# Grouped expert blocks of 128 rows instead of 112 in a decoder layer

**Trace summary.** The page is one execution under the profiler, slowest core; times in us unless marked ns, Lnnn a source line. Parts: engine busy times, 40 slices in busy tenths (PEclk is TensorE's granted clock), DMA queues, the critical chain, the costliest instruction groups (busy, mean ns, idle before and its releaser), DMA issues.

```text
span 324.8 us, 8404 instructions
## 1 busy us (share of the span) xinstructions
PE 278.3 (86%) x2958; PEld 208.5 (64%) x2958; DVE 217.7 (67%) x585; ACT 178.9 (55%) x392; POOL 117.5 (36%) x168
## 2 busy tenths in 40 slices
PE   4573897899899999999999988599999999988781
PEld 4341755666667767767767756366767777977671
DVE  5503773664795895894895897627785555599984
ACT  1431747467767867858858856544445655431330
POOL 8431152032252253253153784500010000288772
PEclk9785799999999999999999997969999999999998
DMA  7538510088394393394370413211123121123211
GB/s 252 193 70 325 165 30 3 6 269 196 70 329 76 71 329 73 78 343 137 111 191 2 131 49 94 67 31 58 45 70 102 47 69 44 44 60 87 58 44 44
DMA packets 26556, 36.23 MB, mean 112 GB/s; under 512 B 3474, under 2 KB 22162, under 8 KB 26514
## 3 DMA queue, kind: packets, MB, share of 16 engines
q1 hardware_dynamic: 25106, 32.71, 34.3%
q0 software_dynamic: 1152, 2.75, 2.9%
q10 hardware_dynamic: 256, 0.23, 0.2%
HBM read 20.36 MB, written 10.67 MB: 96 GB/s over the span
## 4 chain that ended last, share of the span: by engine, by line
PE 44%; issue 21%; DVE 20%; POOL 9%; ACT 3%; DMA 1%; POOLq 0%; SPq 0%; DVEq 0%; ACTq 0%
DVE mx L1054 6%; PE pa L489 5%; PE ppv L611 4%; PE pu L588 4%; PE ps L624 4%; PE pu L719 3%; PE pa L561 2%; PE pa L509 2%; POOL grouped L1386 2%; DVE wex_l L1286 2%; PE pa L527 2%; PE pu L766 2%; PE pa L538 2%; PE pa L516 2%; PE pd L786 2%
## 5 line engine op out<-in xcount | busy, mean ns | idle before, releaser
L1054 DVE TENSOR_REDUCE mx<-pu 112x1 f32<-112x375 f32 x112 | 56.4, 540 | 7.4 <-PE pu L588 7.1
L882 ACT ACTIVATE pr<-ps 125x448 f32<-125x448 f32 x96 | 47.5, 543 | 9.3 <-PE ps L624 6.9
L588 PE MATMUL pu<-kp,qp 128*112 128x375 f16 x112 | 33.3, 346 | 6.7 <-DVE mx L1054 4.7
L624 PE MATMUL ps<-qp,kp 128*125 128x224 f16 x192 | 32.1, 280 | 1.0 <-ACT pr L882 0.7
L1326 POOL TENSOR_SCALAR kf<-kf 128x512 f32<-128x512 f32 x16 | 16.7, 1045 | 33.8 <-ACT kf L833 33.3
L624 PEld LDWEIGHTS ps<-qp,kp 128*125 128x125 f16 x192 | 20.8, 141 | 10.1 <-ACT pr L882 4.9
L588 PEld LDWEIGHTS pu<-kp,qp 128*112 128x112 f16 x112 | 13.6, 129 | 21.0 <-DVE mx L1054 14.9
L1374 POOL TENSOR_TENSOR hd_l<-hd,hd_h 128x224 f16<-128x224 f32 x16 | 10.3, 654 | 44.8 <-ACT hd_h L925 44.5
L611 PE MATMUL ppv<-pr,vx 125*17 125x112 f32 x768 | 26.1, 264 | 0.0
L1346 POOL TENSOR_TENSOR kc_l<-kc,kc_h 128x750 f16<-128x750 f32 x8 | 12.5, 1558 | 33.5 <-ACT kc_h L826 33.4
L489 PE MATMUL pa<-x_both_in,wqk 128*128 128x112 f32 x128 | 18.4, 306 | 4.4 <-DMA wqk<-in_w_q 4.4
(11 more groups left out here) (218 smaller groups left out, 713.1 us busy)
## 6 DMA issues: line engine op xcount, KB each, us to landing
wex<-in_w_experts SPq DMA_DIRECT2D x8, 768.0 KB, 6.9
grouped<-zero SPq DMA_DIRECT2D x9, 672.0 KB, 9.5
vx<-in_ctx_rows SPq DMA_DIRECT2D x8, 408.0 KB, 3.3
kc<-in_ctx_cols SPq DMA_DIRECT2D x8, 375.0 KB, 8.4
kp<-kc_h SPq DMA_DIRECT2D x64, 46.9 KB, 4.5
xb<-grouped SPq DMA_DIRECT2D x19, 112.0 KB, 2.0
grouped<-ys SPq DMA_DIRECT2D x19, 112.0 KB, 1.8
x_both_in<-in_x_both SPq DMA_DIRECT2D x8, 240.0 KB, 9.2
```

Of the source, the lines that this page charges most:

```text
L588: nc.tensor.matmul(max_banks(b)[h % 2][0:T, 0:S2], qp[:, p, h // 2, h % 2], kp[:, p, h // 2], start=True, stop=True).then_inc(max_mm.sem, 1)
L624: mm = nc.tensor.matmul(psc[u % 2][0:CH, n * 2 * T:(n + 1) * 2 * T], kp[:, p, 2 * q + n, c * CH:(c + 1) * CH], qp[:, p, 2 * q + n].rearran ...
L882: nc.scalar.activation(pr[:, u % NP], psc[u % 2][0:CH, 0:4 * T], ACT.Exp, scale=1.0 / 16.0).then_inc(p_ready.sem, 1)
L1054: nc.vector.tensor_reduce(mx[:, h:h + 1], max_banks(b)[h % 2][0:T, 0:S2], AX_X, ALU.max).then_inc(max_ready.sem, 1)
```

**Starting point.**

| | before |
|---|---|
| median of three runs | 327.97 us (327.38 to 329.82) |
| the profiled execution, its own time | 326.48 us |
| its span in the trace | 324.8 us |
| TensorE matmuls busy | 278.3 us, 86% of the span |
| TensorE weight loads busy | 208.5 us, 64% |
| VectorE busy | 217.7 us, 67% |
| ScalarE busy | 178.9 us, 55% |
| GpSimd busy | 117.5 us, 36% |
| read of a block, issue to landing (19 of them, 112 KB) | 2.0 us |
| write of a block (19, 112 KB) | 1.8 us |
| fill of a region (9, 672 KB) | 9.5 us |

**Task.**

```python
logits = jnp.einsum('nh,eh->ne', xt, router_w)
probs = jax.nn.softmax(logits, axis=-1)
scores, expert_idx = jax.lax.top_k(probs, TOP_K)      # TOP_K = 2, E = 8
scores = scores / jnp.sum(scores, axis=-1, keepdims=True)
gate = jnp.zeros((N, E)).at[jnp.arange(N)[:, None], expert_idx].add(scores)
h = jnp.einsum('nh,ehd->end', xt, up_proj)            # up_proj (8, 256, 512)
hidden = jax.nn.silu(h[..., :D]) * h[..., D:]
out_e = jnp.einsum('end,edh->enh', hidden, down_proj) # down_proj (8, 256, 256)
out = jnp.einsum('ne,enh->nh', gate, out_e)
```

**Change tried.** The height of a grouped block was T = 112, the length of a sequence; it is now ROWS = 128, all partitions. A region has 6 x 128 = 768 rows instead of 672, and the number of blocks falls from 19 to 18. Tiles of the S steps get 128 rows or 2 x 128 columns. One S.turn_x, S.up, S.turn and S.down are taken from the list of steps near its end, where the block steps are the last before the dense experts. Tables of region and block starts follow.

```diff
+ROWS = 128
+PARTS = -(-SORTED * T // ROWS)
+REGION = PARTS * ROWS
+BLOCKS = (2 * SORTED * T + E * (ROWS - 1)) // ROWS
...
-    S.down S.up S.down S.turn B.values2 B.values3 S.turn_x B.unit8 B.unit9 S.down S.turn S.turn_x S.up S.up B.unit10
-    B.unit11 S.turn S.down B.values4 B.values5 S.turn S.down V U U S.down V U U U B.gather H H U C.route6
+    S.down S.up S.down S.turn B.values2 B.values3 S.turn_x B.unit8 B.unit9 S.down S.turn S.up B.unit10
+    B.unit11 S.turn S.down B.values4 B.values5 S.down V U U V U U U B.gather H H U C.route6
...
             def fill(e):
-                sp.dma_start(grouped[e * REGION:(e + 1) * REGION].rearrange("(n t) d -> t n d", t=T),
-                             zero[:].unsqueeze(1).to_broadcast([T, SORTED, D])).then_inc(zeroed, 16)
+                sp.dma_start(grouped[e * REGION:(e + 1) * REGION].rearrange("(n t) d -> t n d", t=ROWS),
+                             zero[:].unsqueeze(1).to_broadcast([ROWS, PARTS, D])).then_inc(zeroed, 16)
...
-                sp.dma_start(xb[:, j % NX_S], grouped[bass.ds(at, T)]).then_inc(block_in[j % NX_S], 16)
+                sp.dma_start(xb[:, j % NX_S], grouped[bass.ds(at, ROWS)]).then_inc(block_in[j % NX_S], 16)
...
                 for k in range(KT):
-                    mm = nc.tensor.transpose(pa[0][:, k * T:(k + 1) * T], xb[:, j % NX_S, k * 128:k * 128 + 128], idn[0:T, 0:T])
+                    mm = nc.tensor.transpose(pa[0][:, k * ROWS:(k + 1) * ROWS], xb[:, j % NX_S, k * 128:k * 128 + 128], idn)
...
-                        mm = nc.tensor.matmul(pu[p][0:T, 0:2 * DE], xs[:, p, k], ws[:, bass.ds(weights(j) + k * 2 * DE, 2 * DE)],
+                        mm = nc.tensor.matmul(pu[p][:, 0:2 * DE], xs[:, p, k], ws[:, bass.ds(weights(j) + k * 2 * DE, 2 * DE)],
...
-                nc.scalar.copy(xs_h[:, p].rearrange("p k t -> p (k t)"), pa[0][:, 0:KT * T]).then_inc(xsh_ready.sem, 1)
+                nc.scalar.copy(xs_h[:, p].rearrange("p k t -> p (k t)"), pa[0][:, 0:KT * ROWS]).then_inc(xsh_ready.sem, 1)
```

More of the change, by code:

```diff
@@ L37 @@
 SORTED = 6
-REGION = SORTED * T
-BLOCKS = (2 * SORTED * T + E * (T - 1)) // T
+ROWS = 128
+PARTS = -(-SORTED * T // ROWS)
+REGION = PARTS * ROWS
+BLOCKS = (2 * SORTED * T + E * (ROWS - 1)) // ROWS
 EW = KT * 2 * DE + DE // 128 * D
@@ L47 @@
 SMALL_PARTS = (2 * KT, 4 * M, 128, 2 + E + 1)
-TABLE_PARTS = (T, E, E * SORTED, E * E, BLOCKS * E, BLOCKS)
+TABLE_PARTS = (T, E, E * PARTS, E * E, BLOCKS * E, BLOCKS)
 UPS = [f"up_{half}{e}" for e in range(E) for half in "ab"]
@@ L248, in build @@
         row = sb("row", [T, SORTED, 2], U32)
-        over, parts_of = sb("over", [1, E, SORTED]), sb("parts_of", [1, E])
+        over, parts_of = sb("over", [1, E, PARTS]), sb("parts_of", [1, E])
         below, ends = sb("below", [1, E, E]), sb("ends", [1, E])
@@ L254, in build @@
         where = sb("where", [1, 2, BLOCKS], I32)
-        zero = sb("zero", [T, D])
+        zero = sb("zero", [ROWS, D])
         NX_S = 3
[L257 to L261, removed]
+        xb = sb("xb", [ROWS, NX_S, D])
+        xs_h, xs_l = sb("xs_h", [128, 2, KT, ROWS], F16), sb("xs_l", [128, 2, KT, ROWS], F16)
+        ths, w1s, hds = sb("ths", [ROWS, 2, DE]), sb("w1s", [ROWS, 2, DE]), sb("hds", [ROWS, 2, DE])
+        hs_h, hs_l = sb("hs_h", [128, 2, KT, ROWS], F16), sb("hs_l", [128, 2, KT, ROWS], F16)
+        ys = sb("ys", [ROWS, 2, D])
         yg = wex[0:T, 2, 0:4 * D].rearrange("p (n m d) -> p n m d", n=2, m=2)
@@ L423, in load_block @@
                     sp.wait_ge(xst_mm.sem, xst_mm.at(j - NX_S))
-                sp.dma_start(xb[:, j % NX_S], grouped[bass.ds(at, T)]).then_inc(block_in[j % NX_S], 16)
+                sp.dma_start(xb[:, j % NX_S], grouped[bass.ds(at, ROWS)]).then_inc(block_in[j % NX_S], 16)
             def store_block(j, at):
                 sp.wait_ge(ys_ready.sem, ys_ready.at(j))
-                sp.dma_start(grouped[bass.ds(at, T)], ys[:, j % 2]).then_inc(block_out[j % 2], 16)
+                sp.dma_start(grouped[bass.ds(at, ROWS)], ys[:, j % 2]).then_inc(block_out[j % 2], 16)
             load_x(0, 0)
@@ L464, in _ @@
                 if j < BLOCKS:
-                    rows[j] = sp.value_load(where[0:1, 0, j:j + 1], min_val=0, max_val=E * REGION + REGION - T)
+                    rows[j] = sp.value_load(where[0:1, 0, j:j + 1], min_val=0, max_val=E * REGION + REGION - ROWS)
                     load_block(j, rows[j])
@@ L729, in s_turn @@
                 for k in range(KT):
-                    mm = nc.tensor.transpose(pa[1][:, k * T:(k + 1) * T], hds[:, p, k * 128:k * 128 + 128], idn[0:T, 0:T])
+                    mm = nc.tensor.transpose(pa[1][:, k * ROWS:(k + 1) * ROWS], hds[:, p, k * 128:k * 128 + 128], idn)
                 mm.then_inc(hst_mm.sem, 1)
@@ L741, in s_down @@
                     for k in range(KT):
-                        mm = nc.tensor.matmul(pd[0:T, 0:D], hs[:, p, k], ws[:, bass.ds(weights(j) + KT * 2 * DE + k * D, D)],
+                        mm = nc.tensor.matmul(pd[:, 0:D], hs[:, p, k], ws[:, bass.ds(weights(j) + KT * 2 * DE + k * D, D)],
                                               start=(n == 0), stop=(n == 5))
@@ L935, in s_up @@
                 act.wait_ge(w1s_ready.sem, w1s_ready.back(j, 2))
-                nc.scalar.activation(ths[:, p], pu[p][0:T, 0:DE], ACT.Tanh, scale=0.5 / WSCALE).then_inc(ths_ready.sem, 1)
+                nc.scalar.activation(ths[:, p], pu[p][:, 0:DE], ACT.Tanh, scale=0.5 / WSCALE).then_inc(ths_ready.sem, 1)
             def s_turn(j, p):
@@ L940, in s_turn @@
                 act.wait_ge(sdn_mm.sem, sdn_mm.back(j, 2))
-                nc.scalar.copy(hs_h[:, p].rearrange("p k t -> p (k t)"), pa[1][:, 0:KT * T]).then_inc(hsh_ready.sem, 1)
+                nc.scalar.copy(hs_h[:, p].rearrange("p k t -> p (k t)"), pa[1][:, 0:KT * ROWS]).then_inc(hsh_ready.sem, 1)
             def s_down(j, p):
@@ L946, in s_down @@
                     act.wait_ge(block_out[p], 16 * (j // 2))
-                nc.scalar.copy(ys[:, p], pd[0:T, 0:D]).then_inc(ys_ready.sem, 1)
+                nc.scalar.copy(ys[:, p], pd[:, 0:D]).then_inc(ys_ready.sem, 1)
             def c_store(b, p):
@@ L1170, in c_table @@
                 dve.wait_ge(rank_mm.sem, rank_mm.at(SORTED - 1))
-                nc.vector.tensor_tensor(over[:], pd[0:1, E:2 * E].unsqueeze(2).to_broadcast([1, E, SORTED]),
+                nc.vector.tensor_tensor(over[:], pd[0:1, E:2 * E].unsqueeze(2).to_broadcast([1, E, PARTS]),
                                         part_start[0:1].rearrange("p (e n) -> p e n", e=E), ALU.is_gt).then_inc(table.sem, 1)
@@ L1188, in c_table @@
                 done(8)
-                nc.vector.scalar_tensor_tensor(out=offset[:], in0=skip[:], scalar=-float(T), in1=block_start[0:1],
+                nc.vector.scalar_tensor_tensor(out=offset[:], in0=skip[:], scalar=-float(ROWS), in1=block_start[0:1],
                                                op0=ALU.mult, op1=ALU.add).then_inc(table.sem, 1)
@@ L1200, in s_turn_x @@
                 dve.wait_ge(sup_mm.sem, sup_mm.back(j, 2))
-                nc.vector.tensor_tensor(xs_l[:, p].rearrange("p k t -> p (k t)"), pa[0][:, 0:KT * T],
+                nc.vector.tensor_tensor(xs_l[:, p].rearrange("p k t -> p (k t)"), pa[0][:, 0:KT * ROWS],
                                         xs_h[:, p].rearrange("p k t -> p (k t)"), ALU.subtract).then_inc(xsl_ready.sem, 1)
@@ L1206, in s_up @@
                 dve.wait_ge(hds_ready.sem, hds_ready.back(j, 2))
-                nc.vector.scalar_tensor_tensor(out=w1s[:, p], in0=ths[:, p], scalar=1.0, in1=pu[p][0:T, 0:DE],
+                nc.vector.scalar_tensor_tensor(out=w1s[:, p], in0=ths[:, p], scalar=1.0, in1=pu[p][:, 0:DE],
                                                op0=ALU.add, op1=ALU.mult).then_inc(w1s_ready.sem, 1)
@@ L1211, in s_up @@
                 nc.vector.scalar_tensor_tensor(out=hds[:, p], in0=w1s[:, p], scalar=1.0 / WSCALE ** 2,
-                                               in1=pu[p][0:T, DE:2 * DE], op0=ALU.mult, op1=ALU.mult).then_inc(hds_ready.sem, 1)
+                                               in1=pu[p][:, DE:2 * DE], op0=ALU.mult, op1=ALU.mult).then_inc(hds_ready.sem, 1)
             def s_turn(j, p):
@@ L1216, in s_turn @@
                 dve.wait_ge(sdn_mm.sem, sdn_mm.back(j, 2))
-                nc.vector.tensor_tensor(hs_l[:, p].rearrange("p k t -> p (k t)"), pa[1][:, 0:KT * T],
+                nc.vector.tensor_tensor(hs_l[:, p].rearrange("p k t -> p (k t)"), pa[1][:, 0:KT * ROWS],
                                         hs_h[:, p].rearrange("p k t -> p (k t)"), ALU.subtract).then_inc(hsl_ready.sem, 1)
@@ L1451 @@
     tables[1][:] = np.arange(E) * REGION
-    tables[2][:] = np.tile(np.arange(SORTED) * T, E)
+    tables[2][:] = np.tile(np.arange(PARTS) * ROWS, E)
     tables[3][:] = np.tril(np.ones((E, E))).reshape(-1)
     tables[4][:] = np.repeat(np.arange(BLOCKS), E)
-    tables[5][:] = np.arange(BLOCKS) * T
+    tables[5][:] = np.arange(BLOCKS) * ROWS
```

**After the run.** Run time went down by 0.63%.

The kernel after took 325.84 us in the median of nine runs (324.0 to 326.7), the kernel before 327.54 us in nine runs (326.54 to 329.82). The ratio is 0.9937 with a 95% interval from 0.9908 to 0.9965: by the ratio 2.1 us faster (0.0063 x 327.54), by the two medians 1.7 us; clear of noise and less than 1%. The kernel before was timed again beside the experiments and took 326.89 us there (median of 23 runs) and 327.12 us (seven runs), so tenths of a microsecond depend on which of its runs are compared.

A forecast was written before the change was run, and what follows sets the result against it. TensorE was taken to set the time in the grouped blocks. -2.65 us for the removed block, +1.0 for transposes and +0.1 for fills and reads were summed to about -1.5 us: 326.4 us, range 324.2 to 328.4.

The forecast's parts named there:

- Removed: one block: Grouped-block stretch: one block fewer saves 2.35 us of TensorE matmuls and transposes plus an estimated 0.3 us of gaps, -2.65 us.
- 96% busy: Grouped blocks, 260 to 280 us: TensorE, idle about 4%, sets the time, so its distance between starts prices a block.
- Added: 1.0 us for transposes: Blocks' transposes on TensorE: 128 columns instead of 112, at most 0.03 us a pair, two pairs in 18 blocks, +1.0 us.
- higher stationary loads cost nothing: TensorE weight loads in the blocks: higher loads lie behind moving 256 or 512 columns, so no added time.
- The larger fills: Fills and block reads: 14% more bytes, counted together as +0.1 us.
- Wider copies and splits on engines with room: Turned tiles in the blocks: 256 columns instead of 224, 386 ns becoming about 420 ns, on engines with room.
- The tail starts earlier and keeps its length.: After the blocks: the tail keeps its own order and starts earlier by what the blocks save.
- The way to the other side: Before the blocks: late block read or table idles TensorE, prolonging low clock; costs 3 to 4 us, near 330; no separate chance.

**Why the prediction was right, and where its sum was not.**

**The main cause.** The kernel became 2.1 us faster by the ratio (325.84 us against 327.54 in the medians, ratio 0.9937) because TensorE computes one block fewer. With the count alone changed, eighteen blocks of 112 rows, the kernel took 325.71 us, a ratio of 0.9961 (0.9936 to 0.9987). With the height alone changed, nineteen blocks of 128 rows, it took 328.18 us, a ratio of 1.0048. The higher block is what makes eighteen blocks enough for every distribution of tokens; by itself it brought no gain in time.

These two ratios do not add up to the whole: together they would give no gain (-1.3 and +1.6 us), and the change gained 2.1. A part of this is the granted clock, whose mean differed between the groups of executions. Estimated at one clock (0.01 more of mean granted clock goes with 0.9 us less time within a kernel), the count alone gains 1.5 us, the height alone costs 0.7 and the change gains 1.4 (each within some 0.4 us). So the count accounts for the gain. The height seems to cost less beside eighteen blocks than beside nineteen, but that is at the edge of the noise, and its reason is not shown.

**The forecast of 326.4 us, 1.5 us faster and within 1%,** had sign and size right; 325.84 us lay in its range, which was wide enough to hold no change at all. The sum behind it came out near by luck: two errors offset each other, and there was a gain that it did not have.

**Removed: one block for 2.35 us of TensorE and 0.3 us of gaps, 2.65 in all.** This is the term that was mis-sized. From the second up product to the first cross-attention matmul behind the first dense experts, the stretch that all kernels share at full clock, TensorE's busy time fell by 2.28 us, so its own price was about right. But the gaps did not shrink with the block, they grew by 0.64 us: the last transpose of hidden values now waits 1.00 us for VectorE, a wait that was not there while the removed up product stood in between. The stretch became 1.64 us shorter, and with the count alone changed 1.24 us. When that transpose was put behind the waiting down product, the wait fell to 0.35 us and the stretch by another 0.48 us, in one execution. The step that failed was to take 96% busy as meaning that every block's time lies bare on the path. It was also read from 260 to 280 us only, where VectorE is busy for 4 to 6 us of 10, and held for all blocks; from 230 to 250 us VectorE is busy for 8 of 10. Leaving out three more blocks showed it at scale: taken from the whole phase they shortened the stretch by 1.0 us each, taken next to each other near its end by 1.7 us each (the kernels took 322.83 and 320.11 us, with the kernel before at 326.89 and 327.12 beside them), and neither gave the 2.4 us of the matmuls.

**Added: 1.0 us for transposes that move 128 columns instead of 112.** Over-sized. A pair of transposes went from 0.20 to 0.22 us, which is 0.7 us for the 36 pairs. But I had said that higher stationary loads cost nothing, and they did better: fp16 loads became quicker, and the first pair of nearly every up product went from 0.47 to 0.44 us, about 0.5 us for eighteen blocks. The stretch was 0.1 us longer with nineteen blocks of 128 rows than with nineteen of 112, and 0.4 us shorter with eighteen of 128 than with eighteen of 112. The timed cost of the height alone, 0.7 to 2.4 us by the ratio and some 0.7 us at one clock, is larger than that. What is over seems to lie in front of the second up product, where the one trace of nineteen blocks of 128 rows is 1.05 us longer than that of before, part of it by the clock. The larger fills, for which I counted 0.1 us together with the block reads, are a candidate; they were not tried alone, and this stays open.

**Wider copies and splits on engines with room.** The split grew from 386 to 419 ns, near the 420 that were forecast, and no other of TensorE's waits between the second up product and the dense experts grew.

**The tail starts earlier and keeps its length.** Not quite: from the first matmul behind the first dense experts to the end it lost 0.59 us (0.28 up to the first gather, 0.31 behind it). All kernels that were profiled with the last down product in front of the first dense matmuls have this, the one with eighteen blocks of 112 rows too, and nineteen blocks of 128 rows in the old order do not. So it goes with that order of steps. From the second up product to the end the trace gives -1.64 - 0.28 - 0.31 = -2.23 us of span. The time of an execution outside its span grew from 1.6 to 2.2 us, a term that nobody had counted and whose cause stays open, so some 1.7 us of the 2.23 reach the time: the medians differ by 1.7 us.

**The way to the other side, a longer stretch at low clock in front of the blocks,** did not come from the change. The low stretch was in fact longer in the profiled execution of the kernel before: its first up product took 2.60 us at 1.2 GHz and the same product took 1.31 us at 2.4 GHz after. But of the two kernels with fifteen blocks, which are alike up to that point, one had the long stretch and the other had not (19.34 and 17.87 us for the same work up to the second up product). Whoever compares only the two profiled executions credits the block phase with some 1.4 us that it did not earn.

**What to carry to other kernels.**

Price a removed piece of work twice: by the engine time that goes, and by the waits that it covered; look at what stands on either side of it in the engine's order, and whether an up product's result is needed at once when the filler is gone. When several places could lose the work, try more than one, and first the one where the other engines have room; here three blocks were worth 1.7 us each near the end of the phase, where VectorE was busy for 3 to 6 us of 10, and 1.0 us each when they were taken from all of it. Cut the trace at instructions that all kernels share, and compare sections at equal clock, before reading a difference of 1 or 2 us out of two spans. Set the time beside the span as well, since what lies outside the span can change too.

**What the runs showed of the hardware.**

Fp16 weight loads of 128 columns were recorded with 98 ns and those of 112 columns with 129 to 135 ns: the wider load is the quicker one. It goes with the columns and not with the kernel: in the kernel after, the loads of cross-attention that kept 112 columns still took 130 ns, and in the kernel before, fp16 loads of 128 columns from 112 partitions already took 98. It mattered little, 0.03 us once for each up product, since the other loads lie behind moving 256 or 512 columns and these matmuls kept their 0.11 and 0.22 us from start to start in both kernels. By the Trainium skill, "TensorE: Matmul & The Clock Gate", section "Step-by-step: what each phase is for", the next load may be pulled ahead of a running matmul; the unchanged distances agree with it.

The granted clock changed its course between executions of nearly equal kernels: the work from a transpose of the last self-attention to the second up product took 17.85 to 19.34 us. The profiled execution before had about 7 us at the lower level (granted 0.50, 1.2 GHz) around its first up product, and the one after about 3 us just ahead of it.
